# Cross-attention and expert FFN: order of scores and up, and the shape of the logits product

### What does this kernel compute?

```python
x = x + xattn(layernorm(x), ctx, ctx)        # 16 heads, softmax over 64 keys, output projection
h = layernorm(x)
scores = einsum('bh,he->be', h.mean(axis=1), Wr) + br
top1 = argmax(scores, axis=-1)               # one expert of 8 for a sample
x = x + relu(h @ W1[top1] + b1[top1]) @ W2[top1] + b2[top1]
```

### Which lines change?

The two halves of the scores of sample t-1 are issued one behind the other, and the first half of up behind both. The logits product takes the token sum broadcast to 128 weight columns, and writes all 128 rows of its 8 columns of bank g; the readers still read row 0.

```diff
@@ logits(n)
                 pe.wait_ge(heads_out, min(n + 3, B))
                 if n + 3 > B:
                     pe.wait_ge(route_done, n)
-                nc.tensor.matmul(bank_g[0:1, 0, 0:NE], tok_sum[:, n % NX:n % NX + 1], const("wr"),
+                nc.tensor.matmul(bank_g[:, 0, 0:NE], tok_sum[:, n % NX:n % NX + 1].to_broadcast([P, P]), const("wr"),
                                  start=True, stop=True).then_inc(logit_done, 1)
@@ TensorE's order in a step
                 if live(t - 1):
                     scores_t(t - 1, 0)
+                    scores_t(t - 1, 1)
                 if live(t - 5):
                     up(t - 5, 0)
-                if live(t - 1):
-                    scores_t(t - 1, 1)
                 if live(t - 2):
                     project_o(t - 2)
```

### Where does the old version spend its time?

How to read it: one execution, slowest core, us unless ns; L and a number is a source line. 1 busy time by engine, 2 the same in 40 slices (tenths; PEclk the granted TensorE clock), 3 DMA queues, 4 the chain that set the end, 5 groups by cost and what they waited for, 6 DMA issues and landing times.

```text
span 160.0 us, 4000 instructions
## 1 busy us (share of the span) xinstructions
PE 144.9 (91%) x1188; PEld 102.4 (64%) x1188; DVE 113.1 (71%) x366; ACT 102.5 (64%) x262; POOL 107.6 (67%) x190
## 2 busy tenths in 40 slices
PE   7763987898789999999999999999999999997993
PEld 5432464555366767676767676767776776786782
DVE  6688668999979696969696969777777664641211
ACT  3333499988787767878767676767757466355440
POOL 7229994798999969797949495858282855646110
PEclk9998589999999999999999999999999999999999
DMA  5996435321634363535272626261617145065331
GB/s 151 292 317 215 152 114 208 136 70 39 220 119 165 71 214 99 188 86 199 78 211 71 212 77 213 59 229 46 239 35 238 54 153 172 11 181 174 99 121 37
DMA packets 20229, 23.07 MB, mean 144 GB/s; under 512 B 3952, under 2 KB 15600, under 8 KB 20208
## 3 DMA queue, kind: packets, MB, share of 16 engines
q1 hardware_dynamic: 18352, 21.93, 42.9%
q10 hardware_dynamic: 1856, 0.88, 2.2%
HBM read 12.58 MB, written 2.10 MB: 92 GB/s over the span
## 4 chain that ended last, share of the span: by engine, by line
PE 66%; DVE 15%; POOL 9%; issue 4%; ACT 3%; DMA 2%; SPq 1%; ACTq 0%; POOLq 0%; DVEq 0%
PE bank_q L737 18%; PE bank_e L698 8%; PE bank_g L628 8%; PE bank_f L698 7%; PE bank_a L671 4%; DVE negmax L826 4%; PE bank_a L617 3%; PE bank_e L724 3%; PE bank_a L660 3%; PE bank_g L660 3%; PE bank_f L677 2%; DMA ew<-in_experts 2%; POOL xn L374 2%; PE bank_f L712 2%; POOL heads_n L405 2%
## 5 line engine op out<-in xcount | busy, mean ns | idle before, releaser
L737 PE MATMUL bank_q<-ew,hid_t 128*128 128x128 f32 x256 | 35.1, 281 | 0.5 <-ACT hid_t L526 0.5
L737 PEld LDWEIGHTS bank_q<-ew,hid_t 128*128 128x128 f32 x256 | 30.9, 191 | 1.8 <-issue 1.2
L414 POOL TENSOR_TENSOR x_b<-x,ew 128x256 f32<-128x256 f32 x16 | 11.7, 729 | 22.9 <-DMA ew<-in_experts 22.9
L374 POOL TENSOR_SCALAR xn<-x,mv,rstd 128x128 f32<-128x128 f32 x32 | 25.3, 799 | 1.7
L526 ACT ACTIVATE hid_t<-bank_e,ew 128x256 f32<-128x256 f32 x32 | 13.5, 480 | 9.9 <-PE bank_e L698 9.9
L405 POOL TENSOR_TENSOR heads_n<-heads_t,inv_sum 128x256 f32<-128x256 f32 x16 | 10.1, 630 | 11.6 <-DVE inv_sum L898 11.6
L698 PE MATMUL bank_e<-xn_t,ew 128*128 128x256 f32 x64 | 17.7, 399 | 0.0
L847 DVE TENSOR_TENSOR x<-bank_a,x_bo 128x256 f32<-128x256 f32 x16 | 6.7, 420 | 15.0 <-PE bank_a L671 15.0
L628 PE MATMUL bank_g<-probs_t,v_all 128*32 128x256 f32 x256 | 17.1, 385 | 0.0
L698 PE MATMUL bank_f<-xn_t,ew 128*128 128x256 f32 x64 | 16.6, 381 | 0.1
L891 DVE STREAM_TRANSPOSE heads_t<-bank_g 128x512 f32<-128x512 f32 x16 | 11.4, 715 | 3.8 <-PE bank_g L628 3.1
(11 more groups left out here) (86 smaller groups left out, 374.5 us busy)
## 6 DMA issues: line engine op xcount, KB each, us to landing
q_stack<-q_parts SPq DMA_DIRECT2D x48, 128.0 KB, 2.7
ew<-in_experts SPq DMA_DIRECT2D x16, 320.0 KB, 3.3
ew<-in_experts SPq DMA_DIRECT2D x16, 258.0 KB, 2.6
out_y<-y_sb SPq DMA_DIRECT2D x16, 128.0 KB, 3.3
x_sb<-in_x SPq DMA_DIRECT2D x2, 768.0 KB, 6.7
k_stack<-k_parts SPq DMA_DIRECT2D x6, 128.0 KB, 2.9
k_stack<-k_parts SPq DMA_DIRECT2D x3, 256.0 KB, 2.8
cst<-in_consts ACTq DMA_DIRECT2D x1, 260.0 KB, 3.5
```

Of the source, the lines that this page charges most:

```text
L374: nc.gpsimd.tensor_scalar(xn2[:, par, q, :], x1[:, n % NX, q, :], mv2[:, par, q, 0:1], rstd2[:, par, q, :], ALU.subtract, ALU.mult).then_i ...
L414: nc.gpsimd.tensor_tensor(x1_b2[:, n % 2], x1[:, n % NX], b2_of(n).unsqueeze(1).to_broadcast([P, QT, D]), ALU.add).then_inc(x1b2_done, 1)
L737: mm = nc.tensor.matmul(bank_q[:, 0, q * P:(q + 1) * P], hid_t[:, n % 2, c, q * P:(q + 1) * P], w2_of(n, c), start=(c == 0 and q == 0), st ...
```

### How fast was the old version?

| | |
|---|---|
| time, median of 3 | 161.77 us (161.64 to 162.35) |
| time of the profiled execution | 161.8 us |
| its span in the profile | 160.0 us |
| mean granted TensorE clock | 0.979 of full speed |
| busy share of the span: TensorE matmuls / weight loads | 91% / 64% |
| VectorE, ScalarE, GpSimd | 71%, 64%, 67% |
| chain that ended last: TensorE, VectorE, GpSimd | 66%, 15%, 9% |

### What was expected?

TensorE was taken to bound the kernel from step 5 to step 16. From 161.8 us, 5 us for borders and 1.4 us for the logits product left 155.4 us; predicted 155.5 us, range 154.0 to 158.5.

### Did it help?

The edit saved 3.2% of the run time.

The changed kernel takes 157.19 us (median; runs from 156.14 to 157.29) against 162.06 us before (161.64 to 162.38): 0.968 of the time before, 95% interval 0.965 to 0.971. That is inside the range of the prediction and 1.7 us above its likeliest value. The profiled execution took 157.29 us, with a span of 155.5 us at a mean granted clock of 0.989.

What follows compares the result with a forecast made beforehand.

Steps and rivals of the forecast that it cites:

- TensorE bounds the middle steps: Steps 5 to 16: TensorE busy in nine tenths or more of nearly every slice, waits along its matmuls, 8.1 us a step.
- a border between tiles of 64 and of 128 rows costs about 0.2 us: Between score halves and neighbours: 0.10 us for weights not loaded under matmuls, about 0.1 us pause; four borders become two.
- the logits product of 128 columns saves about 0.1 us a step: At the logits product: wide loads run under the neighbours, saving 0.1 us in some 14 steps, 1.4 us, least certain term.
- no new wait would eat the gain: Second scores would start at about 61.5 us, routing ends before 60.66; VectorE, idle 1.26 us, can follow a 7.6 us step.
- the tail shifts as a whole: At the kernel's end: the tail, behind an expert load, was claimed to shift as a whole; no size given.
- 0.4 us in each of twelve steps: Border saving between project_q, scores, up and project_o: 0.4 us in each of twelve steps, about 5 us in all.
- some 14 steps: Number of steps in which the logits product of 128 columns was estimated to save 0.1 us each, 1.4 us in all.

### Why was the prediction right, and where it was 1.7 us off?

The main cause of the 4.9 us gained: in each of eleven steps in which TensorE has no time to spare, two changes between weight tiles of 64 and of 128 rows are gone. They cost 0.39 us a step, 4.3 us in all; with the reordering alone the kernel took 157.65 us and 7.71 us a step, against 162.0 us and 8.11 us before.

That TensorE bounds the middle steps was right from step 6 on. It was busy without a break in them before and after, at full granted clock, and the step shrank by just what TensorE's own stream lost.

That a border between tiles of 64 and of 128 rows costs about 0.2 us, half of it a weight load that is not hidden under matmuls and half a pause, was right. In the changed kernel scores follow each other every 0.11 to 0.12 us and up (the first FFN product) follows them after 0.21 us, its load starting only then. When up's products were split around the second scores, so that four borders stood in a step again with half the work between, the full 0.39 us came back (8.01 us a step, 161.10 us). Where the second scores stand matters only through the borders. "Mode switching requires drain", says the Trainium skill (TensorEngine Tiling (Array Packing), section Key Properties), which names the change of the mode and not of the tile: the traces agree, as the change from one 64-row tile to the next cost no such pause.

That the logits product of 128 columns saves about 0.1 us a step was right, and so was the reason. Ahead of one column its load idled 0.17 us, ahead of 128 columns it does not; a step fell from 7.71 to 7.62 us in the new order and from 8.11 to 8.01 us in the old. With 32 columns the 0.17 us were back, and a step took 7.75 us. Why the transpose of the maxima with its 32 columns has no pause no run here tells apart; the Trainium skill (TensorEngine Tiling (Array Packing), section Restrictions and Gotchas, Gotcha 2) counts float32 transposes as excluded from column tiling, which would leave it in the full mode.

That no new wait would eat the gain held in the middle: the routing ended 0.6 us ahead of the second scores and VectorE still idled 0.87 us a step. That the tail shifts as a whole did not hold: from the fourteenth logits product to the fifteenth it took 5.46 and 5.45 us in the two profiles of the changed kernel, against 5.02 us before. TensorE idled 0.57 and 0.55 us there ahead of a transpose whose normalised input GpSimd finished only just before it, and GpSimd had waited 3.00 and 2.74 us for an expert's weights (2.18 us before); from the issue of their load to its add of b2 it was 4.9 us in both profiles against 3.7 us before. Why that load was slow there stays open.

The step that was mis-sized is "0.4 us in each of twelve steps" together with "some 14 steps" for the logits product. Eleven steps gained, by 0.39 and 0.10 us: 5.4 us for both parts, where the prediction summed 6.4 us. Step 5 gained nothing (8.26 us before, 8.34 us after), because it follows GpSimd: a wait for the first expert's weights (0.22 us before, 0.39 and 0.68 us in the two profiles after), the add of b2, 1.2 us of spreading keys for a later sample, and the normalised heads, on which project_o (the projection of the heads) and VectorE's next work hang. The page of before showed TensorE at only seven to nine tenths in the slices of that step, and the chain of waits of before had the spreading of keys in it, 1.18 us from 44.04 us on. With the keys spread two steps later the step took 7.58 us instead of 8.59 us in the run beside it (8.34 us in the first profile), and the whole 156.01 us instead of 157.21 us.

The rest of the miss, 0.8 us of the span, lies outside the changed stretch. The profiled execution reached the first logits product 0.48 us later than before, although up to there TensorE's instructions were the same, and lost 0.31 us in the tail. In a second profile of the changed kernel the tail's sum was back at 10.13 us (10.11 before), but only because its last distance came out 0.28 us shorter; the 5.45 us named above stood.

The start came out at 37.47 us in both profiles of the changed kernel, but not in the same way. Up to VectorE's second piece of the low key parts it took 14.15 us before, 15.18 us in the first profile after and 14.63 us in the second; from there to the first logits product 22.84, 22.29 and 22.84 us. The equal sum is luck. The first part goes with the first product of the context rows, two matmuls: they took 0.67 us before and 1.19 us in both profiles after, also 1.19 us with 32 columns in the logits product and with the keys spread later, and 0.67 to 0.86 us in the three others. The second part goes with TensorE's granted clock from 20 to 21 us: where it was 0.50 to 0.62, near the lower level of 1.2 GHz, the part took 22.8 us, where it was 0.84 to 1.00, it took 22.3 to 22.4 us. No run tells whether the slow first product is the change's doing or an accident. Two of the eight executions of the changed kernel took 156.14 and 156.06 us, 1 us less than the others, and no profile of those was kept.

Such differences of the start may also be why the logits product's 1.0 us in the trace (82.32 against 81.30 us for the eleven steps, both in the new order) is only 0.4 us in the times, alone (161.63 against 162.0 us) and on top of the order (157.2 against 157.65 us); this is not shown. The profiled execution with the new order and the old logits product was also 0.49 us shorter in the tail than that of both parts.

### What carries over to other kernels?

Where TensorE is full, count the changes of tile shape in a step and put matmuls of one shape next to each other: each border cost 0.2 us here. A product with few weight columns can act as a shape of its own too (the logits product did, the transpose of 32 columns did not), and a broadcast to 128 columns can be cheaper than the narrow tile. Multiply a saving only by the steps in which the chain of waits runs on the engine that gets faster; one step with another engine's one-off work in it does not join, and moving that work may be worth more than the next saving (0.8 to 1.0 us in that step here, against the 1.0 us of the logits product in eleven steps).

### What did the runs show of the hardware?

A narrower weight tile made the stream slower, not faster: 32 columns 7.75 us a step, one column 7.71 us, 128 columns 7.62 us, although the two loads are 0.14, 0.09 and 0.30 us long in the record. The loads of 128 columns cost next to nothing where they run under matmuls: from the logits product to the down product behind it it is 0.14 us with 128 columns and 0.13 us with one, and ahead of it the pause is gone. The two row halves loaded and ran their scores side by side (both pairs start within 0.01 us), and consecutive pairs came at the 0.11 us of the loads, so consecutive tiles of 64 rows hide their loads among themselves as well.
